# Residual sum of three sequences moved into chunk 6, an earlier turn of the second quantised sequence, and prefetch hints on two last branches

### Which function is being tuned?

```python
def adaln_ffn(x, W, A, Bm, scalings, idx, weight, bias):      # x: 32 x 128 x 1024, float32
    H = einsum('btd,od->bto', x, W)
    xa = einsum('btd,brd->btr', x, A[idx])
    h = H + einsum('btr,bor->bto', xa, Bm[idx]) * scalings[idx][:, None, None]
    amax_h, amax_w = max(abs(h)), max(abs(weight))             # over all 32 sequences
    h_scale = amax_h / (448 * 0.8)
    w_scale = maximum(amax_h, amax_w) / (448 * 0.8)
    hq = (h / h_scale).astype(float8_e4m3fn) * h_scale
    wq = (weight / w_scale).astype(float8_e4m3fn) * w_scale
    return x + einsum('bsd,od->bso', hq, wq) + bias
```

### Which lines change?

Three parts. First, `res` gets two sets of places: in the first pass three of the four are free already in chunk 6, so SyncE loads their bias once chunks 0 to 5 are done, and GpSimd issues the adding DMAs for them ahead of its gather for the own chunk; only the fourth follows the exact row. `cand_h` and `cand_w` move to other places, and the product of `cand_x` and `cand_w` is written over `cand_x`. Second, TensorE turns the second quantised sequence after the fifth of the eight matmuls of the first sequence's second half, instead of after the eighth. Third, the last branches of SyncE and VectorE carry a hint, with its mark ahead of the third of the four sequences' outputs.

```diff
-TURN_Q = {(0, 1): 1, (1, 0): 2, (2, 0): 3}
+TURN_Q = {(0, 1, KT // 2): 1, (1, 0, KT - 1): 2, (2, 0, KT - 1): 3}
+HINT_AT = PER_CHUNK - 2
-    cand_h = at("cand_h", 96, [P, D], f32)
-    cand_terms = at("cand_terms", 100, [P, D + ROWS], f32)
-    cand_w = at("cand_w", 104.5, [P, D + ROWS], f32)
+    cand_h = at("cand_h", 180, [P, D], f32)
+    cand_w = at("cand_w", 96, [P, D + ROWS], f32)
-    res = [at(f"res_{j}", kib, [P, D], f32) for j, kib in enumerate((144, 156, 192, 196))]
+    res = [[at(f"res_{run}_{j}", kib, [P, D], f32) for j, kib in enumerate(places)]
+           for run, places in enumerate(((104, 108, 196, 192), (144, 156, 192, 196)))]
+    @contextmanager
+    def rare(engine, value, hint, name):
+        body, end = f"{name}_body", f"{name}_end"
+        engine.br_ne(value, 1, on_true=end, on_false=body).branch_hint(hint)
+        with nc.body(body, valid_engines=[engine.engine]):
+            yield
+            engine.br(end)
+        nc.switch_bb(end)
...
         # SyncE
-                sp.wait_ge(scales_ready, 2 * run + 2)
-                for j in range(PER_CHUNK):
-                    sp.dma_start(res[j][:, :], bias).then_inc(res_landed[j], 16)
+            def load_bias(run, j):
+                sp.dma_start(res[run][j][:, :], bias).then_inc(res_landed[j], 16)
...
                 for j in range(PER_CHUNK):
+                    if j == HINT_AT and not run:
+                        hints.append(sp.mark_branch_hint_location())
                     for n, part, _ in out_parts(j):
                         sp.wait_ge(out_ready, outputs * run + 2 * j + n + 1)
-                        sp.dma_start(out[tok(Q_ORDER[j]), part], res[j][:, part]).then_inc(stored, 16)
+                        sp.dma_start(out[tok(Q_ORDER[j]), part], res[run][j][:, part]).then_inc(stored, 16)
-            bias_and_out(0)
+            sp.wait_ge(h_ready, PER_CHUNK * (OWN - 1))
+            sp.wait_ge(squared, 2 * (OWN - 1))
+            for j in range(PER_CHUNK - 1):
+                load_bias(0, j)
+            sp.wait_ge(cand_h_done, len(CAND_PARTS))
+            sp.wait_ge(cand_w_landed, 16)
+            load_bias(0, PER_CHUNK - 1)
+            outputs_stored(0)
             sp.wait_ge(again_ready, 1)
             repeat = sp.value_load(again[0:1, 0:1], min_val=0, max_val=1)
-            with sp.If(repeat == 1):
+            with rare(sp, repeat, hints[0], "sp_rerun"):
...
         # GpSimd
+            def add_x_rows(j):
+                row = own_rows[Q_ORDER[j]]
+                pool.wait_ge(res_landed[j], 16)
+                nc.gpsimd.dma_start(res[0][j][:, :], x_rows[row:row + SEQ, :],
+                                    accum_op=ALU.add).then_inc(res_ready[j], 16)
+            for j in range(PER_CHUNK - 1):
+                add_x_rows(j)
             pool.wait_ge(h_ready, PER_CHUNK * OWN)
...
-            for j in range(PER_CHUNK):
-                row = own_rows[Q_ORDER[j]]
-                pool.wait_ge(res_landed[j], 16)
-                nc.gpsimd.dma_start(res[j][:, :], x_rows[row:row + SEQ, :],
-                                    accum_op=ALU.add).then_inc(res_ready[j], 16)
+            add_x_rows(PER_CHUNK - 1)
...
         # TensorE, products2
                             last = nc.tensor.matmul(ps, q_t[:, j, k, :], weights[:, k, part],
                                                     start=k == 0, stop=k == KT - 1)
-                        last.then_inc(out_done, 1)
-                        if (j, n) in turns:
-                            turn_q(turns[j, n], run)
+                            if k == KT - 1:
+                                last.then_inc(out_done, 1)
+                            if (j, n, k) in turns:
+                                turn_q(turns[j, n, k], run)
...
         # VectorE
-                summed = nc.vector.scalar_tensor_tensor(cand_terms[:, part], cand_x[:, part], 1.0, cand_w[:, part],
+                summed = nc.vector.scalar_tensor_tensor(cand_x[:, part], cand_x[:, part], 1.0, cand_w[:, part],
...
                 for j in range(PER_CHUNK):
+                    if j == HINT_AT and not run:
+                        hints.append(dve.mark_branch_hint_location())
...
-            with dve.If(repeat == 1):
+            with rare(dve, repeat, hints[0], "dve_rerun"):
```

More of the change, by code:

```diff
@@ L14 @@
+from contextlib import contextmanager
 import concourse.bass as bass
@@ L402, in _, with outputs_stored @@
                         sp.dma_start(weight_f[:, k, :], weight[k, :, :]).then_inc(weight_landed[k], 16)
-            def bias_and_out(run):
-                sp.wait_ge(scales_ready, 2 * run + 2)
-                for j in range(PER_CHUNK):
-                    sp.dma_start(res[j][:, :], bias).then_inc(res_landed[j], 16)
+            hints = []
+            def load_bias(run, j):
+                sp.dma_start(res[run][j][:, :], bias).then_inc(res_landed[j], 16)
+            def outputs_stored(run):
                 if run:
+                    sp.wait_ge(scales_ready, 2 * run + 2)
+                    for j in range(PER_CHUNK):
+                        load_bias(run, j)
                     sp.wait_ge(quantised, 2 * PER_CHUNK)
@@ L431, in _ @@
                     sp.dma_start(cand_x[:, 0:D], x_rows[r * SEQ:(r + 1) * SEQ, :]).then_inc(every_landed, 16)
-                bias_and_out(1)
+                outputs_stored(1)
                 sp.wait_ge(stored, 2 * 16 * outputs)
@@ L845, in products2 @@
             def products2(run):
-                weights, turns = (weight_q, {(j, 1): j + 1 for j in range(PER_CHUNK - 1)}) if run else (weight_q8, TURN_Q)
+                weights, turns = (weight_q, {(j, 1, KT - 1): j + 1 for j in range(PER_CHUNK - 1)}) if run else (weight_q8, TURN_Q)
                 for j in range(PER_CHUNK):
@@ L1429, in outputs_of @@
                         dve.wait_ge(own_landed_again[Q_ORDER[j]], 16)
-                        then(nc.vector.tensor_tensor(res[j][:, :], res[j][:, :], h_own[:, Q_ORDER[j], :], ALU.add))
+                        then(nc.vector.tensor_tensor(res[1][j][:, :], res[1][j][:, :], h_own[:, Q_ORDER[j], :], ALU.add))
                     for n, part, ps in out_parts(j):
                         dve.wait_ge(out_done, outputs * run + 2 * j + n + 1)
-                        nc.vector.scalar_tensor_tensor(res[j][:, part], ps, rescale[:, 0:1], res[j][:, part],
+                        nc.vector.scalar_tensor_tensor(res[run][j][:, part], ps, rescale[:, 0:1], res[run][j][:, part],
                                                        ALU.mult, ALU.add).then_inc(out_ready, 1)
```

### Where does the old version spend its time?

The page is one execution under the profiler, slowest core; times in us unless marked ns, Lnnn a source line. Parts: engine busy times, 40 slices in busy tenths (PEclk is TensorE's granted clock), DMA queues, the critical chain, the costliest instruction groups (busy, mean ns, idle before and its releaser), DMA issues.

```text
span 220.4 us, 2652 instructions; the slowest of 8 cores (217.8 to 220.4 us)
## 1 busy us (share of the span) xinstructions
PE 202.8 (92%) x992; PEld 121.1 (55%) x992; DVE 145.4 (66%) x223; ACT 110.1 (50%) x114; POOL 66.2 (30%) x43
## 2 busy tenths in 40 slices
PE   0299998999999999999999999999999999999990
PEld 0277885644444444444444444488777887874550
DVE  0284897736684584597493785988985436699770
ACT  2356764577596548586565528721500230198510
POOL 0199998021454253253252010030001001024000
PEclk9999999999999999999999999999999999999998
DMA  4999998308999989258067000030001202069995
GB/s 54 294 325 334 330 347 283 148 19 216 314 302 297 320 284 263 100 157 261 13 155 250 24 24 3 0 95 0 3 0 11 85 3 78 29 181 280 211 280 203
DMA packets 11264, 36.24 MB, mean 164 GB/s; under 512 B 1392, under 2 KB 1904, under 8 KB 11248
## 3 DMA queue, kind: packets, MB, share of 16 engines
q1 hardware_dynamic: 9360, 30.19, 43.6%
q0 software_dynamic: 1600, 5.31, 9.7%
q10 hardware_dynamic: 288, 0.52, 1.5%
HBM read 33.66 MB, written 2.36 MB: 163 GB/s over the span
## 4 chain that ended last, share of the span: by engine, by line
PE 84%; DMA 7%; DVE 3%; SPq 2%; ACT 1%; issue 0%
PE h_ps L567 38%; PE h_ps L731 10%; PE h_ps L569 9%; DMA w_land<-in_W 7%; PE h_ps L873 6%; PE side L546 5%; PE h_ps L812 2%; PE side L551 2%; PE h_ps L586 1%; DVE tok_max L1146 1%; SPq L372 1%; PE h_ps L608 1%; DVE b_lo L1197 1%; PE h_ps L619 1%; PE side L840 1%; SPq L368 1%
## 5 line engine op out<-in xcount | busy, mean ns | idle before, releaser
L567 PE MATMUL h_ps<-w,x 128*128 128x512 f16 x384 | 86.8, 379 | 0.3 <-DVE tok_max L1146 0.3
L567 PEld LDWEIGHTS h_ps<-w,x 128*128 128x128 f16 x384 | 37.0, 98 | 45.6 <-issue 1.1
L1146 DVE TENSOR_REDUCE tok_max<-h_ps 128x1 f32<-128x1024 f32 x29 | 34.8, 1220 | 25.8 <-PE h_ps L586 20.3
L569 PE MATMUL h_ps<-w_hi,x_hi 128*128 128x512 f32 x112 | 29.5, 409 | 9.9 <-ACT w_hi L935 9.5
L916 ACT ACTIVATE sq<-x 128x2048 bf16<-128x2048 f16 x12 | 22.9, 1906 | 21.3 <-DVE sq_sum L1152 21.3
L569 PEld LDWEIGHTS h_ps<-w_hi,x_hi 128*128 128x128 f32 x112 | 21.5, 195 | 15.3 <-DVE x_hi L1217 9.5
L444 POOL TENSOR_SCALAR w<-w_land 128x1024 f16<-128x1024 f32 x8 | 25.1, 3160 | 9.0 <-DMA w_land<-in_W 9.0
L908 ACT ACTIVATE x<-x_land 128x1024 f16<-128x1024 f32 x24 | 24.0, 1046 | 5.8 <-DMA x_land<-in_x_t 5.8
L466 POOL DMA_INDIRECT b_packed<-b_rows,packed_rows x10 | 10.0, 999 | 49.3 <-PE h_ps L586 42.0
L1151 DVE TENSOR_TENSOR sq<-sq 128x1024 bf16<-128x1024 bf16 x16 | 17.1, 1068 | 5.4 <-ACT sq L916 5.3
L476 POOL TENSOR_TENSOR w_sq_sum<-w_sq_sum,w_sq 128x1152 bf16<-128x1152 bf16 x7 | 16.6, 2372 | 0.5 <-ACT w_sq L922 0.4
(11 more groups left out here) (204 smaller groups left out, 257.2 us busy)
## 6 DMA issues: line engine op xcount, KB each, us to landing
x_land<-in_x_t SPq DMA_DIRECT2D x31, 512.0 KB, 7.1
weight_f<-in_weight SPq DMA_DIRECT2D x8, 512.0 KB, 16.1
w_land<-in_W SPq DMA_DIRECT2D x7, 512.0 KB, 14.6
res<-in_bias SPq DMA_DIRECT2D x4, 512.0 KB, 7.6
res<-in_x_rows POOLq DMA_DIRECT2D x4, 512.0 KB, 8.6
out<-res SPq DMA_DIRECT2D x7, 256.0 KB, 4.9
a_land<-in_A SPq DMA_DIRECT2D x1, 512.0 KB, 17.6
b_land<-in_B SPq DMA_DIRECT2D x1, 512.0 KB, 18.3
```

The lines of the kernel that those rows point to most:

```text
L567: nc.tensor.matmul(ps[:, hs], x_16[:, c % 2, k, tok(j)], w_16[:, k, hs], start=k == 0, stop=False)
L569: nc.tensor.matmul(ps[:, hs], x_hi[:, k, tok(j)], w_hi[:, k, hs], start=k == 0, stop=False)
L1146: nc.vector.tensor_reduce(tok_max[:, n:n + 1], h, AX.X, ALU.max, apply_absolute_value=True).then_inc(screened, 1)
```

### What were the times without the change?

| What | us |
|---|---|
| median of 3 runs (lowest, highest) | 222.75 (222.56, 223.44) |
| the profiled execution | 222.7 |
| its span, slowest core (core 4) | 220.4 |
| spans of the 8 cores | 217.8 to 220.4 |
| TensorE busy in the span | 202.8 (92%) |
| VectorE, ScalarE, GpSimd busy | 145.4, 110.1, 66.2 |
| last VectorE operation ends | 214.95 |

### Faster or slower?

Faster: a run takes 0.56% less time than it did.

The changed kernel takes 0.9944 of the time of the kernel before, 95% interval 0.9929 to 0.9959. The medians over 26 runs each are 221.52 us against 222.73 us, a gain of 1.2 us. The few runs in which the cores of one die showed a lower clock and the time was over 10% longer are left out of every ratio and of every mean over runs. The profiled executions have spans of 219.2 us (core 5 is the slowest) and 220.4 us (core 4).

A forecast was written before the change was run, and what follows sets the result against it. The prediction took the kernel as bound by TensorE until 214.44 us, with the last store and the program's closing after VectorE's end at 214.95. Its sum was 222.75 - 1.5 - 0.1, so 221.2 us, range 220.2 to 222.4.

The forecast's parts named there:

- That the tail, from VectorE's end to the end of the span, is the place where the earlier residual acts: After VectorE's end at 214.95 us: DMA engines still behind, full to 216 us; moving 3 MB earlier lets the last store land sooner.
- the term for the last store's landing: Tail: the last 128 KB store lands about as in a quiet stretch, 4.1 minus 2.6, some 1.5 us gained.
- Which transfers mattered: Last 30 us: three of four bias loads and three of four adding DMAs, 3 MB, move to around 130 us.
- The earlier turn of the second sequence: TensorE: gains 0.1 us; transposes can't start before 201.8 us, three remaining matmuls merely fill ScalarE's 0.6 us copy.
- No gain counted for the hints: Hinted branches beside the last store's flight may keep it from becoming the branch that ends last; counted as nothing.
- The way to a slower kernel: Early adds hold up GpSimd's gather for the own chunk, chunk 7 stalls, time near 224.0 us; chance of slower 0.07.
- The other way to no gain: At the end: an unhinted branch or the closing barriers, not the store, end last, about 222.2 us; chance of same 0.27.

### Why was the prediction right, and where it was off?

The prediction was 221.2 us within 220.2 to 222.4, with faster as the likeliest outcome. The measured median of 221.52 us (ratio 0.9944) lies inside. The main cause is of the kind that it named, in a smaller dose than it said: **the stores no longer wait for DMA engines that are busy with the residual.** Before the change, on the slowest core, the adding loads (GpSimd's DMAs that add the rows of x to the bias) held 84.6% of the engines' time from 210 to 212 us, the stores 13.1%; six 256 KB stores needed 5.1 us each in the median, and the engines then worked off the held-up stores when the last ones came. After it, on one of the later cores, the stores had 99.0% and needed 2.5 us. Before the change the DMA engines of the slowest core were still 0.85 busy from 216 to 218 us, 1 to 3 us after the last VectorE operation, and its 128 KB stores landed after 4.1 us; after it they were 0.10 busy on that later core, and the stores landed after 2.8 us (0.46 and 3.1 on the slowest, where an issuing instruction held SyncE for 1.7 us). The tail from VectorE's end to the span's end fell from 4.84 to 4.30 us in the mean of eight cores. With the 4 MB of loads put back at the same late time the tail was 4.72 and the ratio 0.9981 instead of 0.9944, about the same as for the kernel before with nothing but the hinted branches (0.9976); with 5 MB of late loads the stores took 6.1 us and the kernel 1.0098 of the time before.

A second part of the gain was not in the sum. Each run's time is longer than the span of its slowest core, by 2.21 to 2.42 us in the kernels without hinted branches (SyncE's and VectorE's last branches, which carry the hint) and by 1.75 to 1.94 in those with them. So about 0.5 of the 1.2 us lies outside the spans and goes with the hinted branches, and about 0.7 lies in them. That the sum came out 0.3 us from the measured time is in part luck: one term was about twice too large, and another was left out.

Step by step:

- **That the tail, from VectorE's end to the end of the span, is the place where the earlier residual acts: right.** TensorE and VectorE ended at nearly the same time before and after (VectorE from the scales on: 23.15 and 23.07 us), and most of what was gained in the spans lies behind them.
- **The size of the term for the last store's landing, 1.5 us: too large.** It took 4.1 us from the core with the longest tail of one profile and 2.6 us as the quiet landing. The four cores with the longest spans (the later cores below) had 3.7, 3.9, 4.1 and 3.7 us before and 2.7, 3.5, 3.1 and 2.8 after, in the mean 3.85 and 3.0, so the term is 0.8 us, and the tail there fell by 0.63. Two of these four after the change (3.5 and 3.1) are cores on which an instruction that issues one of the last two stores held SyncE for 1.5 and 1.7 us. On the core where the store landed after 2.8 us, SyncE then waited 0.9 us for another engine's queue, against 0.4 on that core before. By the Trainium skill, page "DMA: Bandwidth & Descriptors", section "Anatomy of one DMA — SWDGE (gpsimd) path", a DMA issued by GpSimd takes a fixed time of about 2.0 us plus its bytes at 436 GB/s, which makes an estimate of 2.3 us for 128 KB. The quickest of the medians here, 2.7, of stores that SyncE issues, lies 0.4 above it.
- **Which transfers mattered: wrong.** The prediction counted the 3 MB of bias and adding loads that moved to 130 us, for three of the four sequences, and left those of the fourth alone. With 3 MB of loads running late again, onto places that nothing reads, the gain stayed whole (0.9939, tail 4.23). Only when the fourth sequence's residual also waited for the scales did it go (0.9981, tail 4.72). Both kernels have 4 MB of such loads in the last stretch. In the first the last adding load landed at 210.9 to 211.5 us on the later cores, in the second at 212.7 to 213.5, and in the kernel before at 212.7 to 213.3. What matters is not how much is moved late in the kernel but how early the engines are free for the stores; 1 MB that starts before the scales is enough for that. Whether the early loads of three sequences would suffice with the fourth left late, and nothing put back, was not tried.
- **The earlier turn of the second sequence, 0.1 us: right.** The stretch from the known scales to VectorE's end is 0.08 us shorter in the mean of eight cores. The quantised sequence was ready at 201.8 us before and after. The three remaining matmuls now run during ScalarE's copy, but TensorE waits 0.4 us for that sequence (busy 1.61 of the 2 us from 200 us, against 2.00 before).
- **No gain counted for the hints: a term put at nothing that is not nothing.** The prediction looked for their effect at the last store and in the closing of the program, inside the span, and there is none that can be measured: the kernel before with the hints alone kept its tail (4.73 against 4.84 us) and its longest span (+0.09 us). But its time was 0.9976, interval 0.9954 to 0.9998, because the part outside the spans fell from 2.31 to 1.82 us. On top of the earlier residual the time does not show it: without hints the changed kernel had 0.9939, with them 0.9944. Without them the longest span fell by 1.26 us, in two kernels with hints (one with TensorE's branch hinted too, one with 3 MB of late loads) by 0.90 and 0.83. Why the two gains do not add is open. By the Trainium skill, page "Runtime: NRT & Kernel Launch", section "Instruction fetch mechanics", a taken branch out of the fetched window forces a DMA fetch and stalls the engine. No row here shows such a stall in the span: in the changed kernel, with or without hints, the closing waits were 0.8 to 0.9 us on some cores and 0.2 to 0.5 on the others. Whether the 0.5 us outside the spans is such a fetch, no trace shows. A hint for TensorE's branch as well gave 0.9931, interval 0.9904 to 0.9958, which is no difference that can be told.
- **The way to a slower kernel, a gather on GpSimd held up by the early adds: it did not happen.** The early adding loads were issued at 132.05, 133.36 and 135.13 us, and the gather for the own chunk began at 144.09 us, as in the kernel before.
- **The other way to no gain, that an engine's branch or the closing barriers end last: in part.** On two of the four cores with the longest spans SyncE's wait for other engines after the last store was 0.9 us, against 0.4 to 0.7 on such cores before, and took up part of the earlier landing.

The sum of what can be placed in the spans of one pair of profiles is 0.54 + 0.08 = 0.62 us in the mean of the cores, or 0.71 on the later four. With the 0.48 us outside the spans this makes 1.10 to 1.19 us, against 1.2 us in the time. The changed kernel without hints has no gain outside the spans: there the mean of the cores' spans fell by 0.74 us (218.86 to 218.12) and the longest by 1.26 (220.02 to 218.76), so that part of its gain is that the cores scatter less. In the two other kernels named above the mean fell by 0.69 and 0.60 and the longest by 0.90 and 0.83, so the size of that part is uncertain, and that the backlog made the scatter was not tested by itself.

Open stays how much of the loss with the 4 MB of loads put back came from VectorE's wait of up to 1.3 us for the fourth residual, which brings the last three stores closer together. The kernel without that wait had more traffic, so the two shares can't be separated. In the one profile of that kernel the four cores without such a wait had tails of 4.11 to 4.99 us, mean 4.5, and the four with it 4.69 to 5.32, mean 4.9; in the kernel before the two groups hardly differ (4.9 without the wait, 4.8 with it).

### What carries over to other kernels?

Look at the DMA share behind the last compute operation: where it is near full although little is issued, the last store waits for older traffic, and loads that can start earlier may pay even if nobody waits for them. Here it was enough that the loads were through about 2 us earlier; with 3 MB more out of the way the gain was no larger. Compare the device time with the spans too: what a change does outside the spans shows in no row of the trace. When the metric is the slowest of several cores, take the size of such a term from the mean and the spread over all cores, not from the one that was slowest in one profile.

### What did the runs show of the hardware?

- The landing time of a 128 KB store, counted from the start of its issue, goes with the load of the DMA engines. The median of the last two on the later cores was 2.7 to 2.8 us with a share of 0.1 from 216 to 218 us (changed kernel, two cores), 3.2 to 4.1 with 0.56 to 0.92 (kernel before and the one with 4 MB put back), and 5.8 to 6.2 with 1.06 to 1.14 (5 MB of late loads). Full engines up to shortly before the last store cost little (2.9 us with a share of 0.94 in the window of its issue and 0.15 in the next).
- The load is not all. On some cores an instruction that issues a store holds SyncE for 1.1 to 2.2 us instead of 0.33, and one such core of the changed kernel had a median of 4.2 us with shares of only 0.24 and 0.27 from 214 to 218 us. The cause is open.
- While the adding transfers run, engines with a DMA share of 1.0 to 1.1 moved only 205 to 223 GB/s (204 to 212 us in the kernel before); once they were through, the same share gave about 350. In the same 2 us the adding loads moved 0.33 MB in 84.6% of the engines' time, and the stores of the changed kernel 0.74 MB in 99.0%. A residual of 2 MB added in this way occupies the engines for longer than its bytes suggest.
- SyncE's and VectorE's last branches with a hint, written out by hand, take 0.48 us off the time outside the slowest core's span (2.21 to 2.42 us in every run without, 1.75 to 1.94 in every run with them).
